# Attention and experts kernel: keys and queries transposed in the projections, two orders ahead of the merges changed, all loads of the recurrence paced

## The chip, the cores and the metric

The kernel runs on one core of a Trainium2 chip. The core has TensorE (PE, matrix products), VectorE (DVE), ScalarE (ACT), GpSimd (POOL) and SyncE (SP, which here issues every DMA). The metric is the device time of one execution in microseconds. The kernel before was timed three times: 4367.67 us median, 4363.43 to 4381.44. One more execution was taken by the hardware profiler; its rows are the ones read below.

## The reference

Input x is 8 batches of 512 tokens with 128 features. Two residual blocks follow each other, each behind a layer norm. The first is a linear attention with a delta rule, for 8 heads and 8 modes:

```python
q, k, v = (x @ Wq), (x @ Wk), (x @ Wv)            # 8 heads of 64
beta, tg = sigmoid(x @ Wbeta), sigmoid(x @ Wtg)   # a number per head, mode and token
qr, kr = l2norm(rotary(q, cos, sin)) / 8, l2norm(rotary(k, cos, sin))   # angles per head and mode
g = log(clip(tg * rho, 1e-6))
def step(S, inp):                                 # over the 512 tokens, per mode, batch and head
    S = S * exp(b_g)
    dv = (v_t - k_t @ S) * b_beta
    S = S + outer(k_t, dv)
    return S, q_t @ S
o = sum over modes of softmax(mode_logits) * outputs
x = x + (o * sigmoid(x @ Wg)) @ Wo
```

The second block is a mixture of 8 experts of which every token uses two. The change leaves it alone.

## The kernel before, in words

The program has four stages. `prepare` loads constants, computes the projections (`project`) and the rotary tables (`tables`), and leaves all of it in DRAM. `recurrence` runs the attention. `experts` does the rest.

`project` goes over the 8 batches, software-pipelined by one batch: for each tile of 128 tokens TensorE forms queries, keys, gates and values (L289 to L298), ScalarE copies them out of PSUM and squares them, VectorE sums the squares (L422, L424) and one batch later multiplies queries and keys by the inverse norm into the tile `win` (L470). GpSimd writes negated halves into `win` as well, since the rotation needs (x1, x2) and (-x1, x2) side by side. Tokens lie on the partitions. SP writes `win` to KQ_s with four DMAs of 768 KB a batch, values with eight, gates with 24.

`tables` computes sine and cosine of the angles per head and writes them as TAB_s, two planes of four DMAs of 128 KB for each head.

`recurrence` works through 64 sequences (8 heads by 8 batches, number n = 8 head + batch; the tables change with the head, so at every eighth sequence). A sequence has 8 sub-chunks of 64 tokens, each handled for all 8 modes: 4 pairs of modes, one mode of a pair on each half of the partitions. Step k of the loop does four things side by side:

- the state run of sequence k: per sub-chunk TensorE solves with the inverse (`solve`, L1097 and L1106), ScalarE copies W out (L863), TensorE writes the state (L1120), ScalarE copies the state out (L868), TensorE reads it (L1086), ScalarE forms the residual (L808) and the decayed state (L815); TensorE's `outputs` (L1132, L1134) go to OB and ScalarE's L876 copies them out at the step's end
- sequence k+1: the score matrices of sub-chunk c (L1059, L1063) are multiplied by the decays on VectorE (`take c`, L885); GpSimd and ScalarE prepare these decays (`exponential`, L795, four instructions each, here called exp c). Then VectorE turns the scores so that 128 small triangular systems lie in lanes (L915), eliminates (L922, L923) and turns them back (L933, L934). At the start of the next step TensorE merges these inverses in four small-tile products (L1043 for m = 0, L1045 for m = 1, for the two groups g of sub-chunks), with ScalarE's copies between them (`first_block` L771, `merged` L778 and L780)
- sequence k+2: VectorE rotates keys and queries (`products` L902, L903; `total` L909), reading the tables `tab` and the transposed tile `kqT`; then `decayed` (L894, L897)
- sequence k+3: TensorE turns its `win` into `kqT` by products with the identity (`turn` 0 to 3, 16 matmuls each, L1021), ScalarE copies each out of PSUM (`turned`, L787)

Where a part stands within a step is set by the two tables PE_PLACES and ACT_PLACES: sixteen places, two for each sub-chunk. VectorE has its order written out. SP's order is written in one loop: it waits for a buffer to be free and then issues the load (`load_win` L693, `load_eg` L697, `load_g` L704, `load_tab` L712, `load_col` L718, `load_v` L722), and stores the outputs (L762). EG, the running decays that `decayed` reads, is loaded by two DMAs of 512 KB; G, from which the decays DB are made, by four of 128 KB for each half; the tables of a new head by eight of 256 KB in two rounds of four, and SP waits for each round. ScalarE then scales the tables by the mode weights (`weigh` 0 to 7, L825), which waits for all eight.

Of the kernel before, what the change touches and what calls it, by code (L numbers as in the profile page):

```python
# [25 lines left out]
C = 32  # L26
# [11 lines left out]
WIN = DK * 3 // 2  # L38
# [38 lines left out]
def program(nc, x, Wq, Wk, Wv, Wbeta, Wtg, mode_logits, log_decay, omega_log, Wg, Wo, gate_w, w13, w2,  # L77
# [5 lines left out]

    KQ_s = dram("KQ_s", (H, B, 128, NT, 2 * WIN))
    V_s = dram("V_s", (H, B, SPAN, SUPER, DV))
    G_s = dram("G_s", (H, B, 2, M, T))
    EG_s = dram("EG_s", (H, B, M, T))
    COL_s = dram("COL_s", (H, B, 128, 3, PAIRS, SUPER))
    TAB_s = dram("TAB_s", (H, 2, 2, HALF, PAIRS, T))
# [95 lines left out]
def project(nc, sems, fresh, x, wq, wk, wv, wbt, rho, tri, ones_c, ident, XN_s, raw, KQ_s, V_s, G_s, EG_s):  # L185

    with ExitStack() as ctx:
# [3 lines left out]
        def ps(name, shape):  # L191
# [9 lines left out]
        ssq, less = sb("ssq", [128, 2, 2, NT, H]), sb("less", [128, 2, 2, NT, H])  # L201
        win = sb("win", [128, NT, H, 2 * WIN])
# [4 lines left out]
        QB, KB = [ps(f"q{i}", [128, 512]) for i in range(2)], [ps(f"k{i}", [128, 512]) for i in range(2)]  # L207
        VB, ZB = ps("v", [128, 512]), ps("z", [128, NT, 2 * HM])
        GB, TB = ps("g", [128, 2, NT, HM]), ps("t", [128, 512])

        (l_x0, l_x1, l_x2, dve_s, xn_done, xt_done, xt_copied, pe_q, pe_k, pe_z, pe_v, freed_q, k_copied, freed_k, freed_v,
         summed, std_in, std_out, ss_in, ss_out, logs_in, logs_out, decay_in, g_done, sums, gt_done, raw_s, exp_in, exp_out,
         lowered, flipped, q_done, halves, put_x0, put_x1, put_v0, put_v1, put_g, put_k) = sems[:39]
        l_x, put_x, put_v = (l_x0, l_x1, l_x2), (put_x0, put_x1), (put_v0, put_v1)

        def in_order(begin, tile, after, end):

            begin(0)
            for b in range(B + 1):
                for i in range(NT):  # L220
                    if b < B:
                        tile(b, i)
                    if b:
                        after(b - 1, i)
                if b < B:
                    end(b)
                    if b + 1 < B:
                        begin(b + 1)

        with nc.Block() as block:  # L230
            @block.sync
            def _(sp):
# [3 lines left out]
                def late(b):  # L236

                    sp.wait_ge(gt_done, 3 * (b + 1))
                    for h in range(H):
                        for u, rows in enumerate((gt, gt2)):  # L240
                            sp.dma_start(G_s[h, b, u], rows[M * h:M * h + M, :]).then_inc(put_g, 16)
                        sp.dma_start(EG_s[h, b], egt[M * h:M * h + M, :]).then_inc(put_g, 16)
                    sp.wait_ge(q_done, b + 1)
                    sp.wait_ge(halves, 2 * NT * (b + 1))
                    for i in range(NT):
                        sp.dma_start(KQ_s[:, b, :, i, :].rearrange("h p e -> p h e"), win[:, i, :, :]).then_inc(put_k, 16)

                for b in range(3):
                    load(b)
                for b in range(B):  # L250
                    sp.wait_ge(xt_copied, b + 1)
                    sp.dma_start(XN_s[b], xT[:, b % 2]).then_inc(put_x[b % 2], 16)
                    if b + 3 < B:
                        sp.wait_ge(xt_done, b + 1)
                        load(b + 3)
                    if b:
                        late(b - 1)
                    sp.wait_ge(freed_v, NT * (b + 1))
                    for i in range(NT):
                        for c2 in range(2):  # L260
                            sp.dma_start(V_s[:, b, :, 2 * i + c2, :].rearrange("h t e -> t h e"),
                                         vv[64 * c2:64 * c2 + 64, b % 2, i, :, :]).then_inc(put_v[b % 2], 16)
                late(B - 1)
                for u in range(2):
                    sp.wait_ge(put_x[u], 16 * (B // 2))
                    sp.wait_ge(put_v[u], 16 * 2 * NT * (B // 2))
                sp.wait_ge(put_g, 16 * 3 * H * B)
# [336 lines left out]
def recurrence(nc, sems, fresh, c_mat, ident, weight, KQ_s, V_s, G_s, EG_s, COL_s, TAB_s, O_s):  # L604

    GROUP = SUPER // 2
    with ExitStack() as ctx:
# [67 lines left out]
        def real(n):  # L675
            return 0 <= n < NSEQ
# [908 lines left out]
```

## Time and profile before

| | |
|---|---|
| timed, median of 3 (lowest to highest) | 4367.67 us (4363.43 to 4381.44) |
| span of the profiled execution | 4385.0 us |
| PE busy | 3813.9 us (87%) |
| DVE busy | 3552.6 us (81%) |
| ACT busy | 2905.5 us (66%) |
| POOL busy | 380.0 us (9%) |

The profiled execution's own time is its span, 4385.0 us; it lies 17.3 us (0.4%) over the median of the timed runs. An engine's busy share is a mean over stages: the projections and tables fill the first 8% of the span, the recurrence the next 80%, the experts the rest. Within the recurrence a step is read from one transposition on VectorE (L933, run_TM, once in a step, at its start) to the next: the first stands at 443.9 us, the last at 3862.4 us, 64 of them. When the text says that an operation stands at t + 11, it counts from the L933 of its step.

### The profile page before, as it was taken

The numbers are of one execution on the slowest core, as the hardware profiler recorded it, in microseconds if no ns is written. First come the engines' busy times: TensorE is split into PE (matmuls) and PEld (weight loads), VectorE is DVE, ScalarE is ACT, GpSimd is POOL, SyncE is SP. The second block draws the span as 40 slices with busy tenths as digits, with TensorE's granted clock in tenths as the row PEclk, the third lists the DMA queues.
The fourth block names the chain that finished last, engine by engine and source line by source line (L and its number), as shares of the span: only waits on it lengthen the run. The fifth ranks groups of instructions, "written<-read, shape, count | busy, mean of one in ns | idle before, by whom it ended". The sixth has DMA issues, their size and how long they took to land. (4 is left out here: it accounts for less than half of the span.)

```text
span 4385.0 us, 193447 instructions
## 1 busy us (share of the span) xinstructions
PE 3813.9 (87%) x85713; PEld 3121.1 (71%) x85713; DVE 3552.6 (81%) x6909; ACT 2905.5 (66%) x9768; POOL 380.0 (9%) x220
## 2 busy tenths in 40 slices
PE   5513898999999999998999899999998999979999
PEld 2203787788778878777877778777777787766666
DVE  5676898888889988888898889889898988835665
ACT  5743677777677777777776767777677777744443
POOL 1230010000001000000000001000000000000000
PEclk8756899999899999999999989999999999989999
DMA  4664122222222222222221222232222222121110
GB/s 115 166 173 118 49 57 76 57 57 62 70 57 57 69 69 60 62 53 68 57 66 48 75 57 57 59 77 65 53 58 68 66 56 61 45 67 32 34 34 8
DMA packets 311716, 289.21 MB, mean 66 GB/s; under 512 B 137816, under 2 KB 250336, under 8 KB 308832
## 3 DMA queue, kind: packets, MB, share of 16 engines
q1 hardware_dynamic: 310880, 276.83, 24.5%
q8 instruction: 675, 11.06, 1.1%
q14 instruction: 161, 1.32, 0.1%
HBM read 215.92 MB, written 60.82 MB: 63 GB/s over the span
## 5 line engine op out<-in xcount | busy, mean ns | idle before, releaser
L922 DVE TENSOR_TENSOR run_EL<-run_XL 128x30 f32<-128x30 f32 (+14 forms) x1920 | 643.4, 335 | 66.0
L923 DVE TENSOR_TENSOR run_XL<-run_XL,run_EL 128x30 f32<-128x30 f32 (+14 forms) x1920 | 637.3, 332 | 66.0
L1059 PE MATMUL run_SP<-run_KP 64*32 64x128 f32 x8192 | 581.4, 283 | 21.7 <-DVE run_KP L909 12.2
L992 POOL TENSOR_TENSOR run_DB<-run_DB,run_below 128x1024 f32<-128x1024 f32 x128 | 306.5, 2395 | 3213.9 <-DVE run_KP L909 1758.5
L795 ACT ACTIVATE run_DB<-run_DB,run_col 128x64 f32<-128x64 f32 x2048 | 541.4, 350 | 4.7 <-POOL run_DB L992 1.0
L885 DVE TENSOR_TENSOR run_SC<-run_SP,run_DB 128x512 f32<-128x512 f32 x512 | 341.0, 685 | 248.9 <-ACT run_DB L795 156.3
L1059 PEld LDWEIGHTS run_SP<-run_KP 64*32 64x32 f32 x8192 | 426.5, 111 | 94.5 <-issue 68.1
L802 ACT ACTIVATE run_KD<-run_PR,run_col 128x64 f32<-128x64 f32 x2048 | 481.9, 329 | 17.0 <-PE run_PR L1078 9.1
L808 ACT ACTIVATE run_R<-run_KS,run_col 128x64 f32<-128x64 f32 x1792 | 417.1, 325 | 83.2 <-PE run_KS L1086 83.0
L1063 PE MATMUL run_SP<-run_KP 64*32 64x64 f32 x8192 | 413.9, 231 | 8.6 <-issue 8.6
L815 ACT ACTIVATE run_Sdec<-run_S,run_decay 128x64 f32<-128x64 f32 x1536 | 416.3, 372 | 0.0
L1021 PE MATMUL run_PR<-ident,run_win 128*64 128x128 f32 x4096 | 288.4, 284 | 135.0 <-DMA run_win<-KQ_s 113.3
L868 ACT COPY run_S<-run_KS 128x256 f32<-128x256 f32 x448 | 167.3, 373 | 348.2 <-PE run_KS L1120 345.1
L1106 PE MATMUL run_WP<-run_R,run_XN 64*64 64x64 f32 x7168 | 302.4, 223 | 84.7 <-ACT run_R L808 73.5
L1097 PE MATMUL run_WP<-run_V,run_XN 64*64 64x64 f32 x8192 | 356.2, 229 | 16.8 <-issue 16.1
L902 DVE TENSOR_TENSOR run_tmpv<-run_tab,run_kqT 128x1024 f32<-128x1024 f32 x256 | 313.8, 1226 | 60.3 <-ACT run_kqT L787 58.0
L1132 PE MATMUL run_OB<-run_W,run_SC 128*64 128x64 f32 x4096 | 357.5, 232 | 4.5 <-issue 3.1
L1106 PEld LDWEIGHTS run_WP<-run_R,run_XN 64*64 64x64 f32 x7168 | 246.6, 135 | 158.6 <-ACT run_R L808 128.7
L1078 PE MATMUL run_PR<-ident,run_KP 64*64 64x64 f32 x8192 | 301.7, 224 | 56.3 <-ACT run_KD L802 51.9
L1021 PEld LDWEIGHTS run_PR<-ident,run_win 128*64 128x64 f32 x4096 | 229.6, 141 | 165.0 <-DMA run_win<-KQ_s 113.7
L1078 PEld LDWEIGHTS run_PR<-ident,run_KP 64*64 64x64 f32 x8192 | 267.4, 137 | 111.3 <-issue 101.6
L1097 PEld LDWEIGHTS run_WP<-run_V,run_XN 64*64 64x64 f32 x8192 | 307.6, 144 | 35.1 <-issue 34.9
(200 smaller groups left out, 7523.7 us busy)
## 6 DMA issues: line engine op xcount, KB each, us to landing
run_DB<-G_s SPq DMA_DIRECT2D x512, 128.0 KB, 2.9
run_EG<-EG_s SPq DMA_DIRECT2D x128, 512.0 KB, 6.7
KQ_s<-proj_win SPq DMA_DIRECT2D x32, 768.0 KB, 7.5
run_win<-KQ_s SPq DMA_DIRECT2D x64, 384.0 KB
run_tab<-TAB_s SPq DMA_DIRECT2D x64, 256.0 KB, 7.0
run_V<-V_s SPq DMA_DIRECT2D x128, 128.0 KB, 3.1
V_s<-proj_vv SPq DMA_DIRECT2D x64, 128.0 KB, 3.1
TAB_s<-tab_tab SPq DMA_DIRECT2D x64, 128.0 KB, 2.4
```

The source lines that it names most:

```text
L795: last = act.activation(DB[:, p, c, :], DB[:, p, c, :], ACT.Exp, bias=col[:, n % 3, 0, p, c:c + 1])
L802: last = act.activation(KD[:, n % 2, p, c, :], token_rows[:, c % 2, p, :], ACT.Copy, scale=col[:, n % 3, 2, p, c:c + 1])
L808: last = act.activation(R[:, p, :], KS[:, 0, p, :], ACT.Copy, scale=col[:, k % 3, 1, p, c:c + 1])
L815: last = act.activation(Sdec[:, p, :], S[:, c % 2, p, :], ACT.Copy, scale=decay[:, k % 2, p, c:c + 1])
L922: v.link(dve.tensor_tensor(e, bcast(XL[:, r + 1:, r], 2, done), bcast(XL[:, r, 0:done], 1, rows), ALU.mult))
L923: less = dve.tensor_tensor(XL[:, r + 1:, 0:done], XL[:, r + 1:, 0:done], e, ALU.subtract)
L1021: last = pe.matmul(PR[1][64 * e:64 * e + 64, 128 * i:128 * i + 128], win[:, i, off:off + DK], ident[:, :], start=True, stop=True)
L1059: pe.matmul(out[64 * e:64 * e + C, p].rearrange("p (z u) i -> p z (u i)", z=2), KP[f, key, p, t0:t1], KP[f, kq, p, t0:t0 + SPAN], start=Tr ...
L1063: last = pe.matmul(out[64 * e + C:64 * e + SPAN, p, 0::3, :], KP[f, key, p, t1:t1 + C], KP[f, kq, p, t1:t1 + C], start=True, stop=True)
L1078: last = pe.matmul(token_rows[f, z, p, :], KP[f, n % 3, p, t0:t0 + SPAN], ident[f, f], start=True, stop=True)
L1097: last = pe.matmul(WP[f, 0, p, :], XN[f, p, c, :], V[f, k % 2, c, :], start=(p == 0), stop=(c == 0 and p == PAIRS - 1))
L1106: last = pe.matmul(WP[f, 0, p, :], XN[f, p, c, :], R[f, p, :], start=False, stop=(p == PAIRS - 1))
```

## The change

Five things change together.

1. `project`: the normalised queries and keys go into a tile `unit`, without negated halves and without GpSimd. Two batches later a new part, `flush`, transposes them on TensorE (32 products with the identity a batch), and ScalarE and VectorE copy the results, for even and odd heads, into `kqF`, features on the partitions. KQ_s holds the transposed form, written by one DMA of 2 MB a batch. Queries, keys and values share a ring of three PSUM banks. Values are written by two DMAs instead of eight, gates by three instead of 24.
2. `tables`: a third plane with the negated sine, one more activation of 128x1024 for each head, and twelve DMAs of 128 KB instead of eight. The rotation takes its sign from there.
3. `recurrence`: `turn` (TensorE) and `turned` (ScalarE) are gone. SP loads `kqT` itself, from KQ_s, by six DMAs of 1 MB in sum, into a tile with two halves. The prep of keys stands earlier in both tables.
4. Two orders: ScalarE does exp 4 ahead of the first of the two L780 copies (`merged(k, 1, 0)`), and TensorE the scores of sub-chunk 6 ahead of the last merge; before, both stood behind.
5. Loads in pieces, with two or three under way: before each further piece SP waits until an earlier one has landed. EG goes in eight DMAs of 128 KB, four rounds of two, behind the landing of G; G in two rounds of two; `kqT` in three rounds; the tables of a new head in four rounds of two.

ScalarE at the start of a step, from the copy of the outputs (run_O) to the second L780 or L814; XN is the inverse, ZM a product on the way, DB the decays, W the solved rows. Before:

```order
L876 COPY run_O<-run_OB 128x256
L778 COPY run_ZM<-run_PR 128x4x4x32
L771 ACTIVATE run_XN<-run_XO 32x32x32
L778 COPY run_ZM<-run_PR 128x4x4x32
L771 ACTIVATE run_XN<-run_XO 32x32x32
L780 ACTIVATE run_XN<-run_PR 128x4x4x32
L795 ACTIVATE run_DB<-run_DB,run_col 128x64 x8
L863 COPY run_W<-run_WP 128x256
L780 ACTIVATE run_XN<-run_PR 128x4x4x32
```

The same place in the changed kernel:

```order
L902 COPY run_O<-run_OB 128x256
L812 COPY run_ZM<-run_PR 128x4x4x32
L805 ACTIVATE run_XN<-run_XO 32x32x32
L812 COPY run_ZM<-run_PR 128x4x4x32
L805 ACTIVATE run_XN<-run_XO 32x32x32
L822 ACTIVATE run_DB<-run_DB,run_col 128x64 x4
L814 ACTIVATE run_XN<-run_PR 128x4x4x32
L822 ACTIVATE run_DB<-run_DB,run_col 128x64 x4
L889 COPY run_W<-run_WP 128x256
L814 ACTIVATE run_XN<-run_PR 128x4x4x32
```

Four of the eight decay instructions (exp 4) have moved ahead of the first copy of a merged inverse; exp 5 stands where it stood.

SP where the head changes: the last loads of G, EG and the head tables, then the next load of keys and the store of the outputs. Before:

```order
L704 DMA run_DB<-G_s 32x4x256 x3
L697 DMA run_EG<-EG_s 64x4x512 [waits phase_3,phase_17]
L697 DMA run_EG<-EG_s 64x4x512
L712 DMA run_tab<-TAB_s 32x2048 [waits phase_7,phase_10]
L712 DMA run_tab<-TAB_s 32x2048 x3
L712 DMA run_tab<-TAB_s 32x2048 [waits phase_6]
L712 DMA run_tab<-TAB_s 32x2048 x3
L693 DMA run_win<-KQ_s 128x768 [waits phase_0,phase_8,phase_6]
L762 DMA O_s<-run_O 128x4x64 [waits phase_31]
```

The same place in the changed kernel, from the last two of the eight EG loads on; phase_6 and phase_7 count EG's landings, phase_10 and phase_11 those of the tables:

```order
L722 DMA run_EG<-EG_s 64x512 [waits phase_6]
L722 DMA run_EG<-EG_s 64x512 [waits phase_7]
L742 DMA run_tab<-TAB_s 32x2048 [waits phase_12,phase_13]
L742 DMA run_tab<-TAB_s 32x2048
L742 DMA run_tab<-TAB_s 32x2048 [waits phase_10]
L742 DMA run_tab<-TAB_s 32x2048 [waits phase_11]
L742 DMA run_tab<-TAB_s 32x2048 [waits phase_10,phase_11]
L742 DMA run_tab<-TAB_s 32x2048 [waits phase_11]
L742 DMA run_tab<-TAB_s 32x2048 [waits phase_10]
L742 DMA run_tab<-TAB_s 32x2048 [waits phase_11]
L796 DMA O_s<-run_O 128x4x64 [waits phase_34,phase_11,phase_10]
L709 DMA run_kqT<-KQ_s 64x2x512 [waits phase_0,phase_1,phase_14,phase_13]
```

Each table load but the first two now has a wait for an earlier one's landing, the loads of EG ahead of them too; the load of keys has moved behind the store of the outputs.

The diff, cut to its core:

```diff
@@ recurrence
-        PE_PLACES = [[], ["merge"], ["score 6"], ["score 7"], ["keys 0"], ["next 0"], ["keys 1"], [],
-                     ["turn 0"], ["keys 2"], ["turn 1"], ["keys 3"], ["next 1"], ["turn 2"], ["next 2"], ["turn 3"]]
+        PE_PLACES = [[], ["score 6", "merge"], [], ["score 7"], ["keys 0"], ["next 0"], ["keys 1"], [],
+                     ["keys 2"], [], ["keys 3"], [], ["next 1"], [], ["next 2"], []]
...
-                def load_win(n):
-                    sp.dma_start(win[:, :, :], KQ_s[n // B, n % B]).then_inc(l_win, 16)
+                def load_kq(n):
+                    both = KQ_s[n % B, :, n // B, :].rearrange("(z f) t -> f z t", z=2)
+                    for e in range(2):
+                        rows = slice(64 * e, 64 * e + DK)
+                        if e:
+                            sp.wait_ge(l_kq[1], 48 * n + 16)
+                        sp.dma_start(kqT[rows, n % 2, 0::2, :], both).then_inc(l_kq[e], 16)
+                        for half in range(2):
+                            at, other = 64 * e + HALF * half, HALF * (1 - half)
+                            if e or half:
+                                sp.wait_ge(l_kq[(1 + e + half) % 2], 48 * n + 16 * (1 + e) if half or e else 48 * n)
+                            sp.dma_start(kqT[at:at + HALF, n % 2, 1::2, :], both[other:other + HALF]).then_inc(l_kq[(1 + e + half) % 2], 16)
...
-                    for e in range(2):
-                        sp.dma_start(EG[64 * e:64 * e + 64], EG_s[n // B, n % B, e::2, :].unsqueeze(0).broadcast_to([64, PAIRS, T])).then_inc(l_eg, 16)
+                    at = M * (n // B)
+                    for p in range(PAIRS):
+                        for e in range(2):
+                            if p:
+                                sp.wait_ge(l_eg[e], 64 * n + 16 * p)
+                            sp.dma_start(EG[64 * e:64 * e + 64, p], EG_s[n % B, at + 2 * p + e, :].unsqueeze(0).broadcast_to([64, T])).then_inc(l_eg[e], 16)
...
                             at = 64 * e + C * u
+                            if e:
+                                sp.wait_ge(landed[u], 32 * n + 16)
...
                                 at = 64 * e + HALF * half
-                                sp.dma_start(tab[at:at + HALF, k], TAB_s[h, k, e]).then_inc(l_tab, 16)
+                                if h and 2 * k + e:
+                                    sp.wait_ge(l_tab[half], 64 * h + 16 * (2 * k + e))
+                                sp.dma_start(tab[at:at + HALF, k], TAB_s[h, k + (k and half), e]).then_inc(l_tab[half], 16)
...
                         sp.wait_ge(qd_done, DECAYED * (a + 1))
-                        sp.wait_ge(l_eg, 32 * b)
+                        both_reach(sp, l_gb, 32 * (b + 1))
+                        both_reach(sp, l_eg, 64 * b)
                         load_eg(b)
...
-                def turned(t, r):
-                    act.wait_ge(pe_t, 4 * t + r + 1)
...
-                    act.copy(kqT[:, r, :], PR[1][:, :]).then_inc(act_t, 1)
...
+                    prepare_part(k, "exp 4")
+                    if real(k):
                         merged(k, 1, 0)
-                    prepare_part(k, "exp 4")
@@ project
+                def flush(b, i):
+                    if i == 0:
+                        pe.wait_ge(k_unit, b + 1)
+                        pe.wait_ge(q_unit, b + 1)
+                    for u, filled in enumerate((fill_a, fill_v)):
+                        h = 2 * i + u
...
+                        for t in range(NT):
+                            last = pe.transpose(FB[u][:, 128 * t:128 * t + 128],
+                                                unit[:, b % 2, t, h].rearrange("p z f -> p (z f)"), ident[:, :])
+                        last.then_inc(pe_f, 1)
@@ tables
+                    act.activation(tab[:, u, 2], ang[:, u], ACT.Sin, scale=-1.0).then_inc(done, 1)
```

## Rows read from the trace of the kernel before

**Rows 1.** Windows by stage: us of the stretch, then busy us (instructions) by engine.

```profile
27.00:275.00 248.00, 132.30 (x380) 66.67 (x380) 158.83 (x280) 157.50 (x276) 49.36 (x64) 0.76 0.62 162
275.00:359.00 84.00, 0.00 (x0) 0.00 (x0) 65.17 (x73) 39.76 (x49) 23.95 (x24) 0.50 0.60 141
359.00:443.90 84.90, 40.39 (x672) 33.16 (x672) 62.17 (x100) 31.55 (x101) 8.70 (x3) 0.64 0.42 102
```

**Rows 2.** Windows (PE, PEld, DVE, ACT, POOL, clock, DMA, GB/s): 62 steps, then two.

```profile
443.90:3817.30 3373.40, 3125.90 (x80480) 2663.44 (x80480) 2950.01 (x5518) 2416.19 (x8852) 295.43 (x124) 0.95 0.23 61
1420.17:1471.67 51.50, 49.37 (x1338) 42.01 (x1332) 47.51 (x89) 39.67 (x147) 4.76 (x2) 1.00 0.24 61
923.40:981.20 57.80, 54.10 (x1270) 46.30 (x1266) 47.62 (x90) 37.31 (x139) 4.76 (x2) 0.85 0.20 54
```

**Rows 3.** Windows of the seven steps behind a head change: the first, and their sum.

```profile
759.03:817.54 58.51, 54.13 (x1400) 45.83 (x1400) 47.69 (x89) 47.19 (x173) 4.76 (x2) 0.97 0.20 54
...
sum 421.40, PE 385.90 PEld 326.52 DVE 334.04 ACT 329.70 POOL 33.31; mean PE 55.13 PEld 46.65 DVE 47.72 ACT 47.10 POOL 4.76
```

**Rows 4.** Timeline of VectorE in a step: start us, us, [idle before <-releaser].

```profile
1420.17 2.15 DVE L933 STREAM_TRANSPOSE run_TM<-run_XL 128x1024 f32<-128x1024 f32 x1
...
1433.07 0.69 DVE L885 TENSOR_TENSOR run_SC<-run_SP,run_DB 128x512 f32<-128x512 f32 x1 [1.59 <-ACT run_DB L795]
```

**Rows 5.** Line L885 in the recurrence: whom it waited for, us, times.

```profile
  ACT run_DB L795: 156.3, 63
  PE run_SP L1063: 90.2, 38
```

**Rows 6.** Groups by line: busy us, mean ns, idle before and its main releaser.

```profile
L1021 PE MATMUL run_PR<-ident,run_win 128*64 128x128 f32 x4096 | 288.4, 284 | 135.0 <-DMA run_win<-KQ_s 113.3
L902 DVE TENSOR_TENSOR run_tmpv<-run_tab,run_kqT 128x1024 f32<-128x1024 f32 x256 | 313.8, 1226 | 60.3 <-ACT run_kqT L787 58.0
L787 ACT COPY run_kqT<-run_PR 128x512 f32<-128x512 f32 x256 | 154.0, 601 | 84.9 <-PE run_PR L1021 64.0 <-DVE run_KP L909 19.1
L590 ACT ACTIVATE tab_tab<-tab_ang 128x1024 f32<-128x1024 f32 x8 | 8.5, 1057 | 27.8 <-DVE tab_ang L581 17.7 <-DMA TAB_s<-tab_tab 10.1
```

**Rows 7.** Timeline of ScalarE in the step of group 4.

```profile
1431.28 0.60 ACT L780 ACTIVATE run_XN<-run_PR 128x512 f32<-128x512 f32 x1 [1.33 <-PE run_PR L1045]
1431.90 2.02 ACT L795 ACTIVATE run_DB<-run_DB,run_col 128x64 f32<-128x64 f32 x8
...
1454.76 0.59 ACT L787 COPY run_kqT<-run_PR 128x512 f32<-128x512 f32 x1
1456.68 0.37 ACT L868 COPY run_S<-run_KS 128x256 f32<-128x256 f32 x1 [1.33 <-PE run_KS L1120]
```

**Rows 8.** Timeline at a head change: VectorE, SP's issues (SPq), ScalarE.

```profile
730.50 0.68 DVE L885 TENSOR_TENSOR run_SC<-run_SP,run_DB 128x512 f32<-128x512 f32 x1
...
731.21 1.73 SPq L704 DMA_DIRECT2D run_DB<-G_s  x4
733.03 1.26 SPq L697 DMA_DIRECT2D run_EG<-EG_s  x2
734.40 14.06 SPq L712 DMA_DIRECT2D run_tab<-TAB_s  x8
...
753.27 0.72 ACT L825 ACTIVATE run_tab<-run_tab,weight 128x512 f32<-128x512 f32 x1 [3.51 <-DMA run_tab<-TAB_s]
```

**Rows 9.** DMA issues: count, KB of each, median us from issue to landing.

```profile
run_DB<-G_s SPq DMA_DIRECT2D x512, 128.0 KB, 2.9
run_EG<-EG_s SPq DMA_DIRECT2D x128, 512.0 KB, 6.7
run_tab<-TAB_s SPq DMA_DIRECT2D x64, 256.0 KB, 7.0
TAB_s<-tab_tab SPq DMA_DIRECT2D x64, 128.0 KB, 2.4
```

More of the change, by code:

```diff
@@ L228, in in_order, with nothing @@
                         begin(b + 1)
+        def nothing(*place):
+            pass
         with nc.Block() as block:
@@ L234, in load @@
                     sp.dma_start(xs[:, b % 3], x[b].rearrange("(i p) d -> p i d", p=128)).then_inc(l_x[b % 3], 16)
[L236 to L246, printed above, removed]
@@ L263, in _ @@
-                late(B - 1)
+                for b in range(B + 2):
+                    if b < B:
+                        sp.wait_ge(xt_copied, b + 1)
+                        sp.dma_start(XN_s[b], xT[:, b % 2]).then_inc(put_x[b % 2], 16)
+                        if b + 3 < B:
+                            sp.wait_ge(xt_done, b + 1)
+                            load(b + 3)
+                    if 1 <= b <= B:
+                        sp.wait_ge(gt_done, 3 * b)
+                        for u, rows in enumerate((gt, gt2)):
+                            sp.dma_start(G_s[b - 1, u], rows[:, :]).then_inc(put_g, 16)
+                        sp.dma_start(EG_s[b - 1], egt[:, :]).then_inc(put_g, 16)
+                    if b < B:
+                        sp.wait_ge(freed, item(b, NT - 1, VALUE) + 1)
+                        for c2 in range(2):
+                            sp.dma_start(V_s[b, :, :, c2].rearrange("t i h v -> t i (h v)"),
+                                         vv[64 * c2:64 * c2 + 64, b % 2].rearrange("t i h v -> t i (h v)")).then_inc(put_v[b % 2], 16)
+                    if b >= 2:
+                        sp.wait_ge(fill_a, H // 2 * (b - 1))
+                        sp.wait_ge(fill_v, H // 2 * (b - 1))
+                        sp.dma_start(KQ_s[b - 2], kqF[:, b % 2]).then_inc(put_k[b % 2], 16)
@@ L552, in _ @@
                             at = 64 * e + 32 * q
-                            for k in range(2):
+                            for k in range(3):
                                 sp.dma_start(TAB_s[h, k, e, :, q::2, :], tab[at:at + 32, u, k]).then_inc(put[u], 16)
@@ L670, in recurrence @@
         RUNS, WRITES, DECAYED = SUPER, SUPER - 1, 1 + NT
-        STEPS = range(-3, NSEQ)
+        STEPS = range(-2, NSEQ)
         def real(n):
@@ L839, in prepare_part @@
                         exponential(k + 2, i)
-                    if kind == "turn" and real(k + 3):
-                        turned(k + 3, i)
                 for k in STEPS:
@@ L1147, in prepare_part @@
                         scores(k + 2, i)
-                    if kind == "turn" and real(k + 3):
-                        transposes(k + 3, i)
                 for k in STEPS:
```

263 lines of the change are left out of this document (114 added, 149 removed).

## The prediction

> **What bounds the kernel now.** I first cut the span into stages with windows. The projections take 248.0 us, the tables 84.0, the start of the recurrence 84.9 [rows 1]; the 62 full steps behind them take 3373.40 us, 54.4 each on average [rows 2], so this is where the change is won or lost. Seven of these steps follow a change of head; they take 421.40 us, 60.2 each [rows 3]. The other 55 are left with 2952.0 us, 53.67 each.
>
> What a step could be at best is read from one that runs at the full clock throughout: 51.50 us, with VectorE busy for 47.51 of it [rows 2]. VectorE's timeline in this step has a single wait, 1.59 us at t + 11.3 for the decays of exp 4 [rows 4]. Without it VectorE's row of work takes 51.50 - 1.59 = 49.9 us; the 2.4 us above its busy time are the steps from one dependent instruction to the next. So VectorE's floor is 49.9, and a regular step stands 3.8 above it. The queries on line L885 name what it waits for: ScalarE's exp 4 for 156.3 us in 63 waits, TensorE's scores for 90.2 in 38 [rows 5]; line L902 adds 58.0 us for `kqT` [rows 6]. That is 305 us with the start of the recurrence; the 62 steps stand 55 x 3.77 + 7 x 10.3 = 279 above the floor. The clock decides how long these waits are: in a step of 57.80 us the granted clock was 0.85 instead of 1.00, 30% of the step at half rate, with the same VectorE work, 47.62 us [rows 2]. TensorE's small merges at the head of a step are slow there, and exp 4 and the scores of sub-chunk 6 stand behind them.
>
> **The change part by part.** Regular steps. `turn` goes: TensorE loses 288.4/64 = 4.5 us a step, ScalarE 154.0/64 = 2.4 [rows 6]. The copies stand in the loop that binds these two: behind the copy at 1454.76 ScalarE waits 1.33 us for the state write that TensorE does behind its own turn [rows 7]. Both engines so gain about 4 us of slack under VectorE's 49.9; by itself that gives VectorE only the waits on `kqT`. Exp 4, moved ahead of L780, no longer stands behind its wait of 1.33 us and its 0.60 us [rows 7]: 1.9 us earlier, which is more than the wait of 1.59. In a half-rate step the wait on the merge is about twice as long, and exp 4 comes some 3.3 us earlier. Score 6 moves ahead of the last merge, and so ahead of the solve, write and read that stood between; the merge then starts one score (about 1 us by its place) later, which ScalarE covers with exp 5. A step at full clock is then at the floor, 49.9; one at half rate keeps perhaps 1.9 of its waits, 51.8; with half of the steps of each kind, the mean is 50.9, and I add 0.3 for what else stalls TensorE. 51.2 against 53.67 gives -2.5 x 55 = -136 us. Bounds: 50.2 (nearly all at the floor), -191; 52.7 (only exp 4's 1 us is gained), -53. Nothing else is late on VectorE then, so it becomes the bound and TensorE waits for it ahead of the merges.
>
> Pacing in a regular step costs SP only time: two rounds for G, four for EG, three for `kqT` at about 2.9 us each [rows 9] are 26 us, in a step of over 50, and each load's reader stands 10 us or more behind its landing. I cost it at nothing; if that cover went, it would show as a VectorE wait at t + 5 or a ScalarE wait at the exps.
>
> Head changes. Now: take 7 ends at 731.18; SP issues G in 1.73 us, EG in 1.26, and the table loads in two rounds; weigh 0 starts at 753.27, 22.1 us behind take 7, having kept ScalarE idle for 3.51 [rows 8]. After the change the same stretch is serial: two rounds of G, four of EG, four of tables. Two pieces of 128 KB take at most 2.9 us, four of them 2.9 [rows 9], so G 5.8 and EG 11.6. A round of two table pieces moves 512 KB: at least 2.9, as G's four, at most 7.0, as four table pieces [rows 9]; I take 4.0, nearer the row of the same size. Sum 5.8 + 11.6 + 16.0 = 33.4, between 29.0 and 45.4: weigh 0 comes 11.3 us later (6.9 to 23.3). Behind weigh 0 on ScalarE stand the keys, the residuals, W and the copy of the outputs, and TensorE waits for all of them; `products` of the next step read the same tables. ScalarE and TensorE make up some 4 us of it with their new slack. So VectorE's waits behind a head change go from 60.2 - 49.9 = 10.3 to about 17.6: +7.3 x 7 = +51 us. Bounds: 6.9 - 4 = 2.9 each, +20; 23.3 with nothing made up, +163.
>
> A rule of the Trainium skill speaks against this part: DMA: Bandwidth & Descriptors, Rules for kernel authors, advises to coalesce small transfers into one large one, and its section on the anatomy of one DMA puts a fixed cost of about 2 us on each. By the page, six more rounds than before (ten instead of four) would cost 12 us a head change if nothing hid them. The rows agree in direction (2.9 us for 128 KB, but 7.0 for 256 KB with four under way), and the sum above stands on the rows.
>
> The stages ahead. Projections: each batch gets 32 more transposes, and four copies of 128x512 out of PSUM on each of ScalarE and VectorE; the nearest row is ScalarE's 0.60 us [rows 6], 2.4 us a batch and engine, 19 in all if nothing hid it. Both engines are idle for 36% of this stretch [rows 1], GpSimd's 49 us of work beside VectorE go, and one round more is run at the end: I take +7, from -5 (fewer DMAs at the tail) to +22. Tables: 32 more DMAs of 128 KB are 4.2 MB, 30 us at the 141 GB/s of this stretch, while the DMA share is only 0.60 [rows 1]; the eight more activations (1.06 us each [rows 6]) hide beside VectorE. A median of 2.4 us to landing [rows 9] says that the queue isn't full all the time: +12, from 0 to +30. Start of the recurrence: the first sequence now waits for more rounds, +5 from 0 to +12. Together +24. Experts: 0.
>
> Sum: -136 + 51 + 24 = -61 us on the profiled execution, 4385.0 to 4324. That execution lies 17.3 us over the median of the timed runs, so the forecast for the median is 4367.7 - 61 = 4307.
>
> **The rivals.**
>
> The floor is reached: all regular steps take 50.2. For it speaks that exp 4 and score 6 leave the merges entirely, and that loads with fewer pieces under way may disturb TensorE less; against it, that 17 us of half rate in a step slow the whole chain, not only these two. -191 + 51 + 24 = -116: 4252.
>
> The clock falls in every step. TensorE, with 4.5 us less to do, is idle ahead of each merge, where it now waits for L933. For it speaks that the half-rate step has the same work as the other and differs only in the clock, 0.85 to 1.00 [rows 2]; and that clock costs 57.80 - 51.50 = 6.3 us today. With both orders changed, half rate would leave about 2.4 of it: every regular step at 52.3, -75 + 51 + 24 = 0: 4368, no change. The Trainium skill (TensorE: Matmul & The Clock Gate, HAM oscillation) tells of such a kernel, where the wait in each round brings the clock down in each round; the two step rows show both levels but not which comes with less work. Against it: TensorE still has some 45 us of work in a step of 50.
>
> The head tables come late: table pieces keep their 7.0 us though only two are under way, and weigh 0 slips by 23.3 us, with ScalarE's whole row behind it. -136 + 163 + 24 = +51: 4419, slower. It decides from (136 - 24)/7 = 16 us lost at each head change. For it: ScalarE waits for these loads already today [rows 8]. Against: with two under way each should find twice the bandwidth.
>
> **How the numbers follow.** The forecast (4307) gets 0.40, the floor 0.20, the falling clock 0.24, the late tables 0.16. A measurement of this kernel tells about 0.5%, 22 us, from no change. Faster by more: the first two but for a tail of 0.04, and 0.04 of the third, 0.60. Within: most of the third and the tails, 0.22. Slower: the fourth, and 0.02 of the third, 0.18. The range reaches from under the floor case (4252 with the head cost near its lower bound, 4235) to just above the late tables, 4425. The likeliest case's own range, faster alone, is 4260 to 4345.
>
> **What would show it.** Right: VectorE's wait for exp 4 (L885 on ScalarE's decays) falls from 2.5 us a step to under 0.5, that on the scores to under 0.7; regular steps from L933 to L933 are at 50 to 52 us; weigh 0 stands 33 us behind take 7 and ScalarE waits 15 us for it; steps behind a head change take 65 to 70; the stages ahead are 15 to 30 us longer. Wrong: the granted clock in the 62 steps falls from 0.95 below 0.90 and regular steps stay at 52 or more; or ScalarE's wait at weigh 0 is over 25 us, or under 10; or a new wait on `kqT` or EG stands in VectorE's regular steps, which would mean that SP's rounds are not covered.

## The result and the profile after

The changed kernel took 4499.1 us (median of four runs, 4495.55 to 4508.16) against 4372.88 of the kernel before on the same chip: a ratio of 1.0309, interval 1.0278 to 1.034. It is 3% slower, where 1.4% faster was forecast, and lies above the stated range, which ended at 4425. The profiled execution took 4494.2 us, 109.2 more than before's 4385.0.

The page of the changed kernel, busy time by engine and the granted clock in 40 slices of the span:

```profile
span 4494.2 us, 185933 instructions
PE 3793.4 (84%) x81873; PEld 3075.5 (68%) x81873; DVE 3566.0 (79%) x6933; ACT 2802.2 (62%) x9552; POOL 328.1 (7%) x156
PEclk8865888888898888888988898889888988889999
```

TensorE has 3840 matmuls less (4096 turns gone, 256 transposes added) and is busy for nearly as long as before. The clock row says why: it reads 8 through most of the recurrence, where that of the kernel before mostly read 9.

Windows of the changed kernel as in [rows 1 to 3]: the stages up to the first L959 (the same transposition that was L933 before), then the 62 steps, a step at full clock, one of the usual steps, and the sum over the seven steps behind a head change:

```profile
27.00:276.00 249.00, 168.35 (x636) 97.03 (x636) 164.76 (x304) 174.48 (x308) 0.00 (x0) 0.82 0.42 128
276.00:377.10 101.10, 0.00 (x0) 0.00 (x0) 65.30 (x73) 47.34 (x57) 23.42 (x24) 0.50 0.67 159
377.10:468.50 91.40, 22.97 (x480) 20.31 (x480) 61.13 (x100) 24.81 (x89) 7.58 (x3) 0.59 0.46 123
468.48:3921.39 3452.91, 3083.72 (x76606) 2597.38 (x76608) 2958.42 (x5518) 2295.47 (x8610) 294.52 (x124) 0.88 0.25 71
1304.07:1353.81 49.74, 45.55 (x1260) 38.35 (x1254) 47.34 (x89) 36.51 (x138) 4.75 (x2) 1.00 0.28 76
3702.95:3757.57 54.62, 50.43 (x1241) 42.49 (x1238) 47.73 (x90) 36.52 (x138) 4.76 (x2) 0.88 0.24 69
...
sum 465.36, PE 380.02 PEld 319.89 DVE 334.95 ACT 345.79 POOL 33.20; mean PE 54.29 PEld 45.70 DVE 47.85 ACT 49.40 POOL 4.74
```

The 109 us divide so: the stages ahead of the first full step +24.6 (468.5 against 443.9), the seven steps behind a head change +44.0 (465.36 against 421.40 [rows 3]), the 55 regular steps +35.5 (2987.55 against 2952.00, so 54.32 each instead of 53.67), and +5 in the last step and behind it. The reader should see three things. The granted clock over the steps fell from 0.95 to 0.88. A step without the fall takes 49.74 us, about the floor that the prediction gave VectorE (49.9), but such steps are rare: three of the 55 regular ones. Four take 53.3 to 54.0 us and the other 48 lie between 54.4 and 55.0, in long rows to a few hundredths, where before the regular steps scattered from 50.4 to 58.8. And VectorE's work is the same in both kinds.

One usual step, TensorE's first rows behind L959 (at 3702.95), and a step that stayed at full clock, for comparison:

```profile
3705.10 1.20 PE L1053 MATMUL run_PR<-run_TM,run_SC 32*32 32x32 f32 x64
3707.71 0.42 PE L1069 MATMUL run_SP<-run_KP 64*32 64x128 f32 x2 [1.41 <-DVE run_SC L911]
...
3709.55 1.91 PE L1053 MATMUL run_PR<-run_TM,run_SC 32*32 32x32 f32 x64
...
3713.25 3.62 PE L1055 MATMUL run_PR<-run_XO,run_ZM 32*64 32x32 f32 x64
...
1308.83 0.30 PE L1069 MATMUL run_SP<-run_KP 64*32 64x128 f32 x2 [1.41 <-DVE run_SC L911]
...
1311.95 2.06 PE L1055 MATMUL run_PR<-run_XO,run_ZM 32*64 32x32 f32 x64
```

TensorE finishes the first merge and then waits 1.41 us for VectorE's take 0, because the scores of sub-chunk 3 need a bank that take 0 has to free. Over the whole run it waits there 59 times, 88.2 us in all. In the kernel before the wait was rare, 6.2 us in 10 times: with the turns in its row TensorE came to the first merge later, in the step of [rows 4] at t + 4.6 instead of t + 2.2, and take 0 was done by the time it came to the scores:

```profile
1424.81 1.20 PE L1043 MATMUL run_PR<-run_TM,run_SC 32*32 32x32 f32 x64
```

In the usual step the granted clock goes to half during the wait, at t + 4.3, and stays there until t + 17.9: the merge at 3713.25 takes 3.62 us, the same one at 1311.95 only 2.06. What that costs VectorE:

```profile
3714.37 0.69 DVE L911 TENSOR_TENSOR run_SC<-run_SP,run_DB 128x512 f32<-128x512 f32 x1 [0.19 <-ACT run_DB L822]
...
3718.80 0.69 DVE L911 TENSOR_TENSOR run_SC<-run_SP,run_DB 128x512 f32<-128x512 f32 x1 [1.47 <-PE run_SP L1073]
...
3725.52 0.69 DVE L911 TENSOR_TENSOR run_SC<-run_SP,run_DB 128x512 f32<-128x512 f32 x1 [2.50 <-ACT run_DB L822]
```

The wait for exp 4 at t + 11 is down to 0.19. In its place stand 1.47 us for the scores of sub-chunk 5, which are behind the slow merge, and 2.50 for exp 6, which stands behind the copy of the last merge. The sums over the 55 regular steps say the same: exp 4 went from 138.4 us to 8.6 and the scores of sub-chunk 6 from 39.7 to nothing, but the scores of sub-chunk 5 now cost 73.6, exp 6 132.2 and the scores of sub-chunk 7 17.2, each in 52 steps.

### The profile page after: what moved, and what is told of

It is laid out like the page before. It is cut to its first block and busy times, and to the rows that moved or that the text cites. A ratio compares the mean times of both kernels' runs of the same rounds, so it can differ in the third digit from the quotient of the medians.

```text
span 4494.2 us, 185933 instructions
## 1 busy us (share of the span) xinstructions
PE 3793.4 (84%) x81873; PEld 3075.5 (68%) x81873; DVE 3566.0 (79%) x6933; ACT 2802.2 (62%) x9552; POOL 328.1 (7%) x156
## 5 line engine op out<-in xcount | busy, mean ns | idle before, releaser
L1069 PE MATMUL run_SP<-run_KP 64*32 64x128 f32 x8192 | 721.0, 331 | 232.6 <-DVE run_KP L935 142.2
L1069 PEld LDWEIGHTS run_SP<-run_KP 64*32 64x32 f32 x8192 | 519.9, 130 | 324.7 <-issue 280.3
L1073 PE MATMUL run_SP<-run_KP 64*32 64x64 f32 x8192 | 506.2, 262 | 1.5 <-issue 1.5
L1096 PE MATMUL run_KS<-run_S,run_KP 64*64 64x64 f32 x7168 | 309.5, 226 | 116.5 <-ACT run_S L894 114.1
L1096 PEld LDWEIGHTS run_KS<-run_S,run_KP 64*64 64x64 f32 x7168 | 247.8, 136 | 177.6 <-ACT run_S L894 116.1
L1055 PEld LDWEIGHTS run_PR<-run_XO,run_ZM 32*64 32x64 f32 x8192 | 333.7, 170 | 37.6 <-ACT run_XN L805 20.0
L1055 PE MATMUL run_PR<-run_XO,run_ZM 32*64 32x32 f32 x8192 | 349.3, 249 | 1.1 <-issue 1.1
L1142 PEld LDWEIGHTS run_OB<-run_W,run_SC 128*64 128x64 f32 x4096 | 280.3, 139 | 69.8 <-ACT run_W L889 39.0
L1073 PEld LDWEIGHTS run_SP<-run_KP 64*32 64x32 f32 x8192 | 321.8, 123 | 2.2 <-issue 2.2
```

The lines of the kernel that those rows point to most:

```text
L1055: last = pe.matmul(to[64 * e:64 * e + SPAN], ZM[two, p, c, :], XO[two, p, c, :], start=True, stop=True)
L1069: pe.matmul(out[64 * e:64 * e + C, p].rearrange("p (z u) i -> p z (u i)", z=2), KP[f, key, p, t0:t1], KP[f, kq, p, t0:t0 + SPAN], start=Tr ...
L1073: last = pe.matmul(out[64 * e + C:64 * e + SPAN, p, 0::3, :], KP[f, key, p, t1:t1 + C], KP[f, kq, p, t1:t1 + C], start=True, stop=True)
L1096: last = pe.matmul(KS[f, 0, p, :], KP[f, k % 3, p, SPAN * c:SPAN * c + SPAN], S[f, c % 2, p, :], start=True, stop=True)
L1142: last = pe.matmul(place_of(c - 1), SC[:, 2 + k % 2, p, c - 1, :], W[:, p, :], start=(c == 1 and p == 0), stop=(p == PAIRS - 1))
```

## The experiments

Theory A: without the turns TensorE comes early to the head of each step, stands idle there for VectorE, and its clock falls just where the small-tile merges and the scores are waited for. Rival B: the pacing of the loads, or the two orders, make the half-rate stretch. Steps are means over the 55 regular steps and the seven behind a head change, from windows like those above; the clock is that of the 62 steps. The ratios are of medians, each to the kernel before timed on the same chip; the steps come from the one profiled execution of each run, which lies within 0.6% of its median.

| run | ratio to before (interval) | regular step | behind a head change | clock |
|---|---|---|---|---|
| before | | 53.67 | 60.2 | 0.95 |
| changed kernel | 1.0309 (1.0278 to 1.034) | 54.32 | 66.5 | 0.88 |
| four blocks of work back | 1.0016 (0.9985 to 1.0046) | 51.71 | 67.3 | 0.97 |
| one block in the gap | 0.9781 (0.9724 to 0.9838) | 50.42 | 66.0 | 0.96 |
| two orders back | 1.0461 (1.0386 to 1.0536) | 55.52 | 67.1 | 0.85 |
| all loads unpaced | 1.011 (1.0048 to 1.0171) | 54.53 | 55.4 | 0.89 |
| two merges side by side | 0.9757 (0.9714 to 0.9801) | 50.63 | 66.3 | 0.94 |
| one block at the step's end | 1.0039 (1.0009 to 1.0069) | 52.65 | 65.2 | 0.92 |
| block in the gap, unpaced | 0.9772 (0.9735 to 0.9808) | 51.62 | 56.2 | 0.96 |
| kernel before, two orders alone | 1.0092 (1.0064 to 1.012) | 53.77 | 59.3 | 0.97 |
| merges side by side, tables ahead of EG | 0.9556 (0.9518 to 0.9594) | 50.25 | 55.8 | 0.96 |
| merges side by side, orders back | 0.9907 (0.9867 to 0.9948) | 51.37 | 67.0 | 0.92 |
| one block in mid-step | 0.9985 (0.9963 to 1.0007) | 52.52 | 67.2 | 0.92 |
| block in the gap, tables ahead of EG | 0.9589 (0.9559 to 0.962) | 50.36 | 56.0 | 0.97 |

**Work put back where the turns were.** One block is the products that a turn had, with nobody to read them:

```diff
+                def fill():
+                    for i in range(NT):
+                        for e in range(2):
+                            pe.matmul(PR[1][64 * e:64 * e + 64, 128 * i:128 * i + 128], ident[:, 0:DK], ident[:, :], start=True, stop=True)
-                     ["keys 2"], [], ["keys 3"], [], ["next 1"], [], ["next 2"], []]
+                     ["keys 2"], ["fill"], ["keys 3"], ["fill"], ["next 1"], ["fill"], ["next 2"], ["fill"]]
```

> The changed kernel with four blocks of 16 products of the identity put back on TensorE in the second half of each step (as long as the old turns, read by nobody, no copies on ScalarE). Theory A (without the turns TensorE runs ahead of VectorE, stands idle at the head of each step, and its clock falls there in every step): regular steps go from 54.6 us at a clock of 0.87 to about 50.3 at 0.98 or more, 4499 to about 4270. Rival B (the paced loads or the two orders make the half-rate stretch): TensorE has only more work, regular steps stay at 54 to 55, 4490 to 4510.

4372.94 us, neither number. The clock came back to 0.97 and the regular steps to 51.71, so the clock goes with the missing work, against rival B. But the work itself now costs: the 34 regular steps with no half rate take 51.1 us on average, not 49.8. TensorE hardly waits for VectorE ahead of the scores any more (11.8 us in 6 times, against 88.2 in 59), so its own row probably binds again.

**One block in the gap.**

```diff
                         merge(k, 0, 0)
+                        fill()
                     prepare_part(k, "score 3")
```

> The changed kernel with one block of 16 such products between the first merge and the scores of sub-chunk 3, where TensorE is idle for 1.41 us in each step. Theory A in its narrow form (this one wait brings the clock down): regular steps at about 50.3 us, 4270, with a quarter of the added work of the run with four blocks. A in its wide form (the missing dense work before the merge counts, wherever it stood): between, 4270 to 4450. Rival B: 4490 to 4510.

4280.64 us, the number of the narrow form. Regular steps are at 50.42, 41 of the 55 at 49.8 to 49.9. A dead block of 1.26 us of TensorE work a step (80.7 us in the trace, over 64 steps) makes the kernel some 5% faster than the changed one.

**The two orders as before.**

```diff
-                    prepare_part(k, "exp 4")
                     if real(k):
                         merged(k, 1, 0)
+                    prepare_part(k, "exp 4")
-        PE_PLACES = [[], ["score 6", "merge"], [], ["score 7"], ...
+        PE_PLACES = [[], ["merge"], ["score 6"], ["score 7"], ...
```

> The changed kernel with the two orders as before: exp 4 behind the first copy of a merged inverse, score 6 behind the last merge. Theory A: the clock still falls in every step, and VectorE's waits grow by some 2 us a step, 4499 to about 4600. Rival B in the form that the orders bring the clock down: regular steps near 51 to 52, about 4350 to 4400.

4571.57 us: the orders don't bring the clock down, it is even lower without them (0.85). The orders are worth 1.2 us a regular step here.

**All loads unpaced.**

```diff
-                            if p:
-                                sp.wait_ge(l_eg[e], 64 * n + 16 * p)
...
-                                if h and 2 * k + e:
-                                    sp.wait_ge(l_tab[half], 64 * h + 16 * (2 * k + e))
...
-                        both_reach(sp, l_gb, 32 * (b + 1))
```

> The changed kernel with all waits between the pieces of a load taken out (G, EG and kqT issued at once, EG not behind G, the head tables in two rounds of four as before). Theory A: only the seven steps behind a head change shrink, from 66.5 to about 60 us, 4499 to about 4450, and the regular steps stay at 54.6 and a clock of 0.87. Rival B in the form that the pacing brings the clock down: regular steps vary again from 50 to 58, mean about 52 to 53, and 4340 to 4400.

4422.04 us: A's case. Regular steps stay at 54.53 with the clock at 0.89, and rival B falls in this form too. The pacing costs more at the head changes than I had it: 11.1 us each, with steps behind a head change below those of the kernel before (55.4 against 60.2), and the first L959 comes 9.7 us earlier.

**No work added, only an order changed.**

```diff
                         merge(k, 0, 0)
-                    prepare_part(k, "score 3")
-                    if real(k):
                         merge(k, 0, 1)
+                    prepare_part(k, "score 3")
                     prepare_part(k, "score 4")
```

> The changed kernel with one order more: TensorE does the second merge (group 1, m = 0) right behind the first and the scores of sub-chunk 3 behind it, so that the wait of 1.41 us for VectorE is filled by work that the step has anyway; no work is added. If the idle time itself brings the clock down (theory A, narrow form): regular steps at 50 to 50.5 us, about 4280, like the run with a block in the gap. If it is thin work that does (the merges' small tiles keep the engine issuing but hardly using the array), the clock falls all the same, as the two merges now stand side by side: 54 to 55, about 4490.

4258.85 us, with no work added. The second merge needs nothing from VectorE beyond L959, so it fills the time in which the scores wait. The clock doesn't stay up throughout: 33 of the 55 regular steps still have some half rate in their first 20 us, but they take 51.2 us on average, where those of the changed kernel take 54.6. How long TensorE waited ahead of the scores in the changed kernel, in the one with the block in the gap, in this one, in the one with the block at the step's end and in the one with it in mid-step (us in all, times, longest):

```profile
PE run_SP L1069 <- DVE run_SC L911: 88.2, 59, 5.9
...
PE run_SP L1069 <- DVE run_SC L911: 26.9, 46, 5.6
...
PE run_SP L1069 <- DVE run_SC L911: 25.9, 42, 5.6
...
PE run_SP L1069 <- DVE run_SC L911: 84.3, 59, 6.1
...
PE run_SP L1069 <- DVE run_SC L911: 51.4, 59, 5.5
```

**The same block elsewhere.** At the end of the step, where turn 3 stood, and in mid-step, behind `keys 2`:

```diff
-                     ["keys 2"], [], ["keys 3"], [], ["next 1"], [], ["next 2"], []]
+                     ["keys 2"], [], ["keys 3"], [], ["next 1"], [], ["next 2"], ["fill"]]
...
-                     ["keys 2"], [], ["keys 3"], [], ["next 1"], [], ["next 2"], []]
+                     ["keys 2"], ["fill"], ["keys 3"], [], ["next 1"], [], ["next 2"], []]
```

> The changed kernel with one block of 16 products at the end of the step, where the last turn stood, just ahead of the last solve: the same added work as the run with the block in the gap, some 2 us earlier. If the place of the work in the step decides, and the neighbourhood of the merge is near enough: as with four blocks or better, 4290 to 4370. If only work inside the idle gap helps: the clock still falls in nearly every step, 4450 to 4500.

4391.85 us.

> The changed kernel with one block of 16 products in the middle of the step (behind the keys of the first group), a control for the block in the gap: the same added work, the idle time of 1.41 us left as it is. If the idle time in the merges decides: steps at 54 to 55 and a clock near 0.87, 4480 to 4500. If any added work holds the clock: 4280 to 4380.

4383.44 us, close to the upper end of "any added work holds the clock". Neither run lies where either theory had it in full. Against the changed kernel even work far from the gap gains some 2 us a regular step (52.65 and 52.52), and against the block in the gap it loses as much. In both runs some steps are at 49.8 and others at 53 to 55. The block in mid-step was no clean control: the wait ahead of the scores, 1.41 us in the changed kernel, was 0.6 to 0.7 us in many of its steps, 51.4 us in all. At the end of the step the block left the wait nearly as it was, 84.3 us, and 18 of the 55 regular steps kept the full clock all the same. So the wait alone does not decide.

What orders these five runs is how long TensorE ran at half rate in the first 20 us of a regular step: 12.7 us on average in the changed kernel (54.32 a step), 7.7 with the block at the end (52.65), 6.3 with it in mid-step (52.52), 4.5 with the merges side by side (50.63), 2.1 with the block in the gap (50.42).

Where the fall comes can be read from the traces too. In the changed kernel it fell 51 times in the first 20 us of a regular step, 50 of these during the wait of 1.4 us ahead of L1069 or within 1.7 us of its end. With the block in the gap such falls are down to 15 and with the merges side by side to 32; 12 and 22 of them came during another wait or in the 3 us behind it, TensorE's for L959 ahead of the first merge (median 1.1 and 1.9 us). So theory A holds in a wider form: an idle stretch of TensorE at the head of the step stands at most of the falls, and the wait for take 0 was the one that the changed kernel had in every regular step.

**Clock and pacing together.**

> The block in the gap together with all loads unpaced. If the two losses are separate (the clock 4 us in each regular step, the pacing 11 us at each head change and 10 us at the start): 4281 - 78 - 9, about 4195, with regular steps at 50 and steps behind a head change at 53 to 55. If the unpaced loads disturb TensorE once it runs at the full clock (the reason one could have for pacing): regular steps 51 to 52, about 4250.

4269.56 us, near the second case. Steps behind a head change fall to 56.2, but the regular ones rise from 50.42 to 51.62, though the mean clock of the 62 steps is 0.96 in both. The rows of TensorE's waits with the releaser "issue" (the engine waited for nothing that the profile shows) show what the pacing may be good for; first the largest of the kernel with paced loads, then the two largest of the one without:

```profile
PE run_PR L1055 <- issue: 4.5, 10, 1.6
...
PE run_PR L1044 <- issue: 38.4, 37, 2.3
PE run_SP L1058 <- issue: 16.4, 13, 2.0
```

L1055 and L1044 are the same merge, L1058 are the scores. Pauses of some 1 us each at that merge went from 4.5 us in all to 38.4, most of them with loads in flight. The clock went down at the head of the step more often: 39 of the 55 regular steps have some half rate in their first 20 us, 16 with paced loads, and 35 of the 38 falls there came during such a pause or in the 3 us behind it. Pacing is not the whole of it: the same row has only 4.5 us, in 5 times, in the changed kernel with all loads unpaced, and 20.9 us, in 25 times, in the one with the block in mid-step, whose loads are paced.

**The orders alone, in the kernel before.**

> The kernel before with the two orders alone (exp 4 ahead of the first copy of a merged inverse, score 6 ahead of the last merge), turns, loads and all else as before. By the prediction's step the waits on exp 4 and on score 6 go, some 1.5 to 2 us a regular step: about 4370 - 95 = 4275. If the orders help only where the clock stays up and TensorE's own row binds with the turns in it: 0 to -40, 4330 to 4370.

4413.03 us, 0.9% slower than before and slower than both numbers. The regular step is 53.77, and VectorE's waits at that line are more and shorter:

```profile
  ACT run_DB L795: 125.4, 115
  PE run_SP L1064: 81.8, 85
```

Against 156.3 in 63 and 90.2 in 38 [rows 5]. In the 55 regular steps exp 4 went from 138.4 us to 34.0, but exp 6 costs 76.8 that it didn't cost before, and the wait for `kqT` rose from 13.7 to 40.8. So what exp 4 gains is lost in the main at exp 6 and at `kqT`.

**The orders, once the clock stays up.**

> The kernel with the two merges side by side, with exp 4 and score 6 put back behind the merges. It tells what the two orders are worth once the clock stays up. By the prediction's step (1.5 us of waits on exp 4 in a step at full clock, and more in one at half): 4259 + 55 x 1.5 to 2 = about 4350. If they are worth nothing at the full clock: 4255 to 4275.

4345.76 us: ratio 0.9907 against 0.9757 with them, so the orders are worth 1.5% of the time; in the two profiled executions that is 0.7 us a regular step (51.37 against 50.63) and as much behind a head change. Steps repeat here too, at 51.2 with one wait of some 1.4 us at t + 11, which is exp 4's. The wait ahead of the scores is small here, 12.0 us in 6 times, and still the clock is 0.92: TensorE now waits for L959 ahead of the first merge, 161.4 us in 55 times, and in 52 of the 55 regular steps the clock fell during that wait or within 1.9 us of its end.

**The tables ahead of EG.** On top of the two merges side by side; all pieces stay paced, and only SP's order at a head change is another:

```diff
                         load_g(b, 1, l_gb)
+                        if real(b + 1) and b % B == B - 1:
+                            sp.wait_ge(rot_k, 2 * (b + 1))
+                            sp.wait_ge(weighed, 8 * (b // B + 1))
+                            both_reach(sp, l_gb, 32 * (b + 1))
+                            load_tab(b // B + 1)
                         sp.wait_ge(qd_done, DECAYED * (a + 1))
...
                         load_eg(b)
-                    if real(b) and real(b + 1) and b % B == B - 1:
...
-                        load_tab(b // B + 1)
```

> The kernel with the two merges side by side, and at a head change SP loads the tables ahead of EG instead of behind it; all pieces paced as in the changed kernel. If EG's four rounds ahead of the tables are what makes weigh 0 late (33 us behind take 7, of them 10.5 for EG's issues and 6 for G's): weigh 0 comes about 23 us behind take 7, as in the kernel before, steps behind a head change go from 66.3 to about 56 to 58, 4259 to about 4195. If the late tables are hidden by something else, or EG becomes the late one: over 62 us a step, 4240 to 4260.

4188.72 us, near the first number. The first head change in the changed kernel (take 7, SP's issues, weigh 0), as [rows 8] has it of before:

```profile
762.77 0.69 DVE L911 TENSOR_TENSOR run_SC<-run_SP,run_DB 128x512 f32<-128x512 f32 x1 [0.33 <-PE run_SP L1073]
...
763.49 3.64 SPq L732 DMA_DIRECT2D run_DB<-G_s  x4
769.73 10.49 SPq L722 DMA_DIRECT2D run_EG<-EG_s  x8
780.33 13.20 SPq L742 DMA_DIRECT2D run_tab<-TAB_s  x8
...
796.70 0.72 ACT L852 ACTIVATE run_tab<-run_tab,weight 128x512 f32<-128x512 f32 x1 [14.39 <-issue]
```

And with the tables first:

```profile
744.88 0.69 DVE L911 TENSOR_TENSOR run_SC<-run_SP,run_DB 128x512 f32<-128x512 f32 x1 [0.26 <-PE run_SP L1073]
...
751.87 12.87 SPq L742 DMA_DIRECT2D run_tab<-TAB_s  x8
768.38 10.90 SPq L722 DMA_DIRECT2D run_EG<-EG_s  x8
...
768.40 0.72 ACT L852 ACTIVATE run_tab<-run_tab,weight 128x512 f32<-128x512 f32 x1 [3.97 <-issue]
```

From the end of take 7 to weigh 0: 33.2 us in the changed kernel, 22.8 here. The releaser "issue" in these two rows is not to be taken at its word, since weigh waits on two semaphores; the last table pieces were issued some 3 us earlier.

> The block in the gap (instead of the two merges side by side) with the head tables loaded ahead of EG. If the clock and the late tables are separate losses: 4281 - 7 x 9 = about 4215. If the earlier tables disturb TensorE as the unpaced loads did: 4260 to 4280.

4202.34 us, somewhat below the first number, so the two losses are separate. With the merges side by side or with the block, the tables ahead of EG give the same gain, 10 us a head change. The run with the merges side by side and the tables first is the fastest, 4.4% under the kernel before and without any idle work.

## Why the prediction was wrong, step by step

- **Regular steps, the failed step.** The forecast was 51.2 us, from "half of the steps of each kind" at 49.9 and 51.8. The share failed, and so did the price of a step at half rate. Half of each kind is about what the kernel before had (22 of its 55 regular steps at the full clock throughout), and the prediction in effect kept it for a kernel in which TensorE has less to do. Of the changed kernel's 55, 52 had a stretch at half rate, because the slack that the sum gave TensorE became a wait of 1.41 us at the head of the step. And a half-rate step cost 4.9 us above the floor (54.62 against 49.74), not 1.9: I had moved exp 4 and score 6 out of reach of the slow merges and overlooked the scores of sub-chunk 5 and exp 6, which still stand behind them (1.47 and 2.50 us in the usual step). Instead of -136 us it was +35.5. The floor itself was met: 49.74, forecast 49.9.
- **The rival "the clock falls in every step"** had the mechanism, with 0.24, and its price was too small by the same term: 52.3 a step, measured 54.32. With 54.32 its sum would have been +36 + 51 + 24 = +111, 4479, near the measured 4499. The argument held against it, that TensorE has some 45 us of work in a step of 50, was of no use: the mean share (45.55 of 49.74 in the full-clock step) says nothing on where the idle time sits. The sign of it that I had asked for, a clock below 0.90 in the 62 steps, is there: 0.88.
- **A wait in each round.** The Trainium skill (TensorE: Matmul & The Clock Gate, HAM oscillation — how this bites in real kernels) tells of a kernel whose wait for a load brings the clock down in every round of its loop. The trace agrees on the rounds: 52 of the 55 regular steps had a stretch at half rate, here with a wait of 1.41 us for VectorE. Three steps had the same wait and kept the clock, so it needn't fall each time.
- **The orders.** The waits on exp 4 and score 6 went as the sum had it (138.4 us to 8.6 and 39.7 to nothing in the regular steps). Without the turns the orders are worth 1.2 us a regular step in the changed kernel and 0.7 with the merges side by side; with the turns, in the kernel before, nothing.
- **Head changes.** Weigh 0 33.2 us behind take 7 (forecast 33.4), ScalarE waiting 14.4 (15), +44.0 us in all (+51). The term of the tables was nearly right in sum by 16.4 us from first issue to weigh 0 (16.0), and the pieces landed in 3.6 us, not in the 7.0 of the slower rival. On the worth of the pacing there I had nothing: against unpaced loads it costs 11 us a head change, and without it these steps are under those of before (55.4 against 60.2).
- **The stages ahead.** +24.6 us, forecast +24, but the sum is right by luck, since its terms are not. By stage, the projections came out 1 us longer by the end of their work and the tables' stage some 17 us (of the windows, 101.1 against 84.0), with 6.5 in the start of the recurrence; forecast were 7, 12 and 5.

What stays open: why the same wait of 1.41 us left the clock up in three steps, and why work far from the gap also helps in some steps. No run here tells it. That the load pieces disturb TensorE by holding up its instructions is an inference from the pauses marked "issue". They are long with unpaced loads and the block in the gap, but short in the changed kernel with unpaced loads, and long again with paced loads and the block in mid-step; so by what path they come, and how much of them the pacing takes away, is not shown.

## What to carry to other kernels

Before counting work taken off TensorE as gain, look up what it will wait for next and where that wait falls: an idle stretch of 1.4 us ahead of work that others wait for went with a loss (4.9 us in a step whose clock fell) above what the work removed had taken (4.5 us). If the clock falls in a loop, look for work of the loop that can be moved into the gap before adding any; here swapping two parts gave 5% on the changed kernel. When loads are paced, the one whose reader waits first goes first in the queue.

## What the runs showed of the hardware that was not expected

- Steps lock to one length. With the clock falling in nearly each, 48 of the 55 regular steps of the changed kernel took 54.4 to 55.0 us, in long rows the same to a few hundredths, and in the kernel with the merges side by side and the orders back most took 51.2; before, they scattered over 8 us.
- The clock fell at short idle stretches. In the changed kernel 50 of the 51 falls in the first 20 us of a regular step stood at a wait of 1.4 us, and with unpaced loads and the block in the gap 35 of 38 at pauses with a median of 1.4 us. A wait of that length did not always bring it down: three regular steps of the changed kernel kept the full clock.
- Half rate can cost nothing: with the merges side by side 18 of the 35 regular steps of 49.8 to 49.9 us ran at half rate in a part, since nothing on VectorE's row waited for that part.
- The mean clock does not tell the cost. The block in the gap has 0.96 with paced loads and with unpaced ones, but the regular step is 50.42 in one and 51.62 in the other.
